# A graph layer with attention and experts: sums cleared in 36 pieces on GpSimd, one root earlier, the first edge weights ahead of a flag

## The diff under test

- The one memset of `zT[:, 0:4]` (128 x 12960) becomes 36 memsets of 128 x 360, and the two waits on it count to 36.
- ScalarE takes the root of the row lengths (`n_norm`) after tile NT - 3, not after the last tile.
- On PE the first edge-network layer `hidden(0)` stands directly behind the first stage, then come the broadcast of the groups' first targets (`first_ps`), the weights of the first two groups (`weights(0)`), and only then the sum for the flag. `weights(0)` gets a wait for the last tile to be read, since it now writes banks that the first stage used.

```diff
+ZERO_COLS = 3 * STRAY_WIN
+assert NZ % ZERO_COLS == 0
+ZERO_PIECES = 4 * (NZ // ZERO_COLS)
...
-            nc.gpsimd.memset(zT[:, 0:4], 0.0).then_inc(S["zeroed"], 1)
-
-            pool.wait_ge(S["zeroed"], 1)
+            for b in range(4):
+                for z in range(0, NZ, ZERO_COLS):
+                    nc.gpsimd.memset(zT[:, b, z:z + ZERO_COLS], 0.0).then_inc(S["zeroed"], 1)
+
+            pool.wait_ge(S["zeroed"], ZERO_PIECES)
...
                 if t % TB == TB - 1 and t // TB + 2 < NODE_TURNS:
                     root(t // TB + 2)
-            act.wait_ge(S["size_ready"], 1)
-            A.activation(n_norm, n_size, ACT.Sqrt, scale=float(D)).then_inc(S["norm_ready"], 1)
+                if t == NT - 3:
+                    act.wait_ge(S["size_ready"], 1)
+                    A.activation(n_norm, n_size, ACT.Sqrt, scale=float(D)).then_inc(S["norm_ready"], 1)
...
-            dve.wait_ge(S["zeroed"], 1)
+            dve.wait_ge(S["zeroed"], ZERO_PIECES)
...
-            pe.wait_ge(S["consts_in"], 16)
-            pe.wait_ge(S["first_row"], 1)
-            T.matmul(ps[:, 7, 0:EG], ones[0:1, :], first_f, start=True, stop=True).then_inc(S["first_ps"], 1)
-
-
             def hidden(i):
...
+            pe.wait_ge(S["later_in"], 16 * 14)
+            hidden(0)
+            pe.wait_ge(S["consts_in"], 16)
+            pe.wait_ge(S["first_row"], 1)
+            T.matmul(ps[:, 7, 0:EG], ones[0:1, :], first_f, start=True, stop=True).then_inc(S["first_ps"], 1)
+            pe.wait_ge(S["scaled"], 1)
+            pe.wait_ge(S["y_sb"], NT)
+            weights(0)
             pe.wait_ge(S["strays_sum"], 1)
             T.matmul(ps[0:1, 6, 0:1], flag_f[:, 0:1], ones[:, 0:1], start=True, stop=True).then_inc(S["flag_ps"], 1)
-            pe.wait_ge(S["later_in"], 16 * 14)
-            hidden(0)
-            pe.wait_ge(S["scaled"], 1)
+            q_input_transposes(0)
             pe.wait_ge(S["flag_ready"], 1)
-            weights(0)
-            q_input_transposes(0)
```

## The computation

```python
xn = _layernorm(x, axis=-1)                      # x: 3125 nodes x 256
x = x + _L0_gnn_ref(xn, ...) + _L0_mix_ref(xn[None], ...)[0]
x = x + _L0_ffn_ref(_layernorm(x, axis=-1)[None], ...)[0]

# _L0_gnn_ref, over 53125 edges sorted by their target node:
y0 = x0 @ lin1_w0 * a * inv_mul                  # one small product for each node
y1 = jnp.einsum('nuc,uv->nvc', x1, lin1_w1) * a[:, :, None] * inv_mul
h = silu(edge_scalars @ fc_w1 / sqrt(8)) * 1.679 # edge network
w = h @ fc_w2 / 8.0
xg0, xg1 = y0[edge_src], y1[edge_src]            # gather of the source rows
mids = ...                                       # w * gathered row * edge attributes
agg = jax.ops.segment_sum(mids, edge_dst, num_segments=n)
```

## The kernel as it stood

| | before |
|---|---|
| time, median of 3 runs | 951.13 us (951.01 to 952.05) |
| the profiled execution: its own time, its span | 950.69 us, 948.7 us |
| busy: PE, DVE, POOL, ACT | 90%, 64%, 53%, 27% of the span |
| chain that ended last, by engine | PE 38%, POOL 37%, issue 13%, DVE 5%, DMA 4% |
| chain that ended last, its largest line | POOL w_sb L392 (the gathers), 35% |

### One profiled run, no edit

The page is one execution under the profiler, slowest core; times in us unless marked ns, Lnnn a source line. Parts: engine busy times, 40 slices in busy tenths (PEclk is TensorE's granted clock), DMA queues, the critical chain, the costliest instruction groups (busy, mean ns, idle before and its releaser), DMA issues.

```text
span 948.7 us, 25299 instructions
## 1 busy us (share of the span) xinstructions
PE 856.0 (90%) x9781; PEld 609.8 (64%) x9781; DVE 607.2 (64%) x1681; ACT 258.7 (27%) x631; POOL 505.8 (53%) x510
## 2 busy tenths in 40 slices
PE   6799999999999879989999887987789999999994
PEld 6577676777667567656665665877335667776663
DVE  8678788887878888877887874232202445544434
ACT  3633233323322353123343311223002211112220
POOL 4277777777777777777777770000453233323211
PEclk9899999999999999999999987555799999999998
DMA  9436563333333333333333334013132333344200
GB/s 302 134 110 173 153 169 111 111 111 105 108 108 110 107 110 105 110 107 111 108 108 109 107 107 141 29 56 117 62 121 89 107 124 122 104 143 143 75 13 9
DMA packets 51155, 105.45 MB, mean 111 GB/s; under 512 B 12721, under 2 KB 32716, under 8 KB 48994
## 3 DMA queue, kind: packets, MB, share of 16 engines
q0 software_dynamic: 24240, 63.37, 23.1%
q1 hardware_dynamic: 24642, 39.20, 12.6%
q10 hardware_dynamic: 2160, 1.35, 0.5%
HBM read 88.48 MB, written 17.90 MB: 112 GB/s over the span
## 4 chain that ended last, share of the span: by engine, by line
PE 38%; POOL 37%; issue 13%; DVE 5%; DMA 4%; ACT 1%; DVEq 0%; POOLq 0%; SPq 0%; ACTq 0%
POOL w_sb L392 35%; PE ps L1366 12%; PE ps L1355 11%; DMA w_sb<-y_dram,idx_sb 3%; PE ps L1301 2%; POOL buf_dram L413 2%; PE ps L1084 2%; PE ps L1319 2%; PE ps L1310 2%; PE ps L1104 2%; PE ps L1137 1%; DVE region L746 1%; PE ps L1346 1%; PE ps L1131 1%; PE ps L1096 1%
## 5 line engine op out<-in xcount | busy, mean ns | idle before, releaser
L392 POOL DMA_INDIRECT w_sb<-y_dram,idx_sb x416 | 404.8, 973 | 154.4 <-issue 122.5
L746 DVE TENSOR_TENSOR region<-ps,w_sb 128x384 f32<-128x384 f32 x416 | 210.1, 546 | 0.0
L1163 PE MATMUL ps<-work,region 128*64 128x24 f32 x2496 | 203.0, 217 | 0.0
L1165 PE MATMUL ps<-work,region 128*64 128x24 f32 x2496 | 200.1, 212 | 0.0
L1165 PEld LDWEIGHTS ps<-work,region 128*64 128x64 f32 x2496 | 182.1, 139 | 0.0
L1163 PEld LDWEIGHTS ps<-work,region 128*64 128x64 f32 x2496 | 181.0, 139 | 0.0
L1160 PE MATMUL ps<-work,region 128*64 128x24 f32 x832 | 118.1, 221 | 42.3 <-DVE region L746 41.0
L1160 PEld LDWEIGHTS ps<-work,region 128*64 128x64 f32 x832 | 82.0, 138 | 86.2 <-DVE region L746 66.9
L1161 PE MATMUL ps<-work,region 128*64 128x72 f32 x832 | 136.8, 247 | 0.0
L742 DVE TENSOR_TENSOR region<-ps,w_sb 128x256 f32<-128x256 f32 x208 | 87.2, 419 | 75.3 <-DMA w_sb<-y_dram,idx_sb 69.4
L1137 PE MATMUL ps<-fc_sb,h_sb 64*128 64x256 f32 x832 | 123.2, 416 | 0.6 <-ACT h_sb L503 0.6
(11 more groups left out here) (186 smaller groups left out, 1136.9 us busy)
## 6 DMA issues: line engine op xcount, KB each, us to landing
w_sb<-in_w SPq DMA_DIRECT2D x8, 1024.0 KB
zT<-in_w SPq DMA_DIRECT2D x8, 1024.0 KB
w_sb<-y_dram,idx_sb POOLq DMA_INDIRECT x416
resid<-in_x SPq DMA_DIRECT2D x5, 640.0 KB, 10.0
y_dram<-region SPq DMA_DIRECT2D x25, 128.0 KB, 1.7
out<-resid SPq DMA_DIRECT2D x5, 640.0 KB, 3.3
buf_dram<-zeros SPq DMA_DIRECT2D x8, 387.0 KB
zT<-buf_dram SPq DMA_DIRECT2D x8, 387.0 KB, 5.2
```

The lines of the kernel that those rows point to most:

```text
L392: pool.indirect_dma_start(xg[:, k, j, :], None, y_dram[:], bass.IndirectOffsetOnAxis(ap=idx_sb[:, g, j:j + 1], axis=0)).then_inc(rows_in[k ...
L746: last = V.tensor_tensor(prod[:, b, j, 128:512].rearrange("p (c a u) -> p c a u", c=3, a=2), bc(w[:, j, 128:256].rearrange("p (a u) -> p a ...
L1163: T.matmul(bank[0:64, c - 1], prod[:, b, j, c * P:c * P + 64], m[:, 0], start=False, stop=(j == GT - 1 and c == 3), skip_group_check=True)
L1165: last = T.matmul(bank[64:128, 3], prod[:, b, j, c * P + 64:(c + 1) * P], m[:, c], start=False, stop=(j == GT - 1 and c == 3), skip_group_ ...
```

## Measured

Change in run time: +0.19%.

| | before | after |
|---|---|---|
| time, median of 21 runs each | 951.45 us (949.63 to 953.70) | 953.36 us (951.13 to 955.75) |
| ratio of after to before | | 1.0019, 95% interval 1.0011 to 1.0028 |
| the profiled execution: its own time, its span | 950.69 us, 948.7 us | 955.75 us, 953.8 us |
| clearing on GpSimd ends | 11.65 us | 13.03 us |
| first gather begins | 39.57 us | 41.36 us |

A forecast was written before the change was run, and what follows sets the result against it. The edge stage was taken to run at GpSimd's pace, so only an earlier first gather pays: 3.0 us less 0.1 us for the root, 951.1 - 2.9 = 948.2 us, range 946.9 to 949.7.

The forecast's parts named there:

- the edge stage goes at GpSimd's pace and the time follows its first gather: Edge stage: gaps between gathers are GpSimd's 0.3 us of issue; only starting the first gather, at 39.57 us, sooner pays.
- the first stage is held up by the memset: First stage: VectorE's 128x5 operation, 0.17 us elsewhere, took 4.14 us, ending at 11.67 us with the 10.90 us memset.
- should get in after one piece: Clearing: with 36 pieces of about 0.3 us each, VectorE's held-up operation starts after one piece.
- gain of up to 4.0 us: First stage: VectorE gains up to 4.0 us by getting in between the pieces of the clearing.
- The rival named beside the forecast: Clearing: pieces leave VectorE no usable gap, 0.1 us overhead each, ending 3 us later; about 953.5 us; slower 0.05.
- 1.9 to 4.0 us comes through, 2.9 us in all: First stage: at least PE's 1.9 us idle is gained, up to 4.0 us; middle 3.0 us, less 0.1 us for the root.
- ran its first tiles at the full granted clock: PE, first stage: more than 1.9 us may come through if its first tiles run faster without the idle gap.
- the root between two tiles costs 0.1 us: ScalarE, first stage: the root of the row lengths, now between two tiles, costs 0.1 us.
- the other two parts keep the products from becoming the new wait when gathers start sooner: Behind the last tile: earlier root and new PE order prevent a product wait; no wait and no gain by themselves.

## Afterwards

### Why the prediction was wrong

The main cause: the 36 pieces of the clearing follow each other with no pause, and VectorE was kept out not until the end of one piece but until the end of all 36. They took 12.28 us where the single memset took 10.90 us, so the operation on VectorE that the first stage waits for, a 128x5 addition, ended at 13.06 us instead of 11.67 us, and everything behind it moved back: the first gather of the edge stage, whose start the time follows, came 1.79 us later, and the kernel took 1.9 us longer. Of the 1.79 us about 1.39 us comes from this wait; 0.28 us more came while PE ran its first tiles at the lower clock, and 0.11 us from ScalarE's root, which now stands ahead of the last tile. With the single memset put back and the rest of the change kept, the kernel took 951.25 us against 951.11 us. With nothing changed but a pause of GpSimd after each piece, that operation took 0.17 us and the kernel 948.70 us against 951.11 us (ratio 0.9969, 0.9953 to 0.9986).

**That the edge stage goes at GpSimd's pace and the time follows its first gather: right.** In the trace of every kernel that was run, no gap between gathers was longer than the 0.3 us that GpSimd needs to issue one. The first gather moved from 39.57 to 41.36 us, 1.79 us, and the median from 951.45 to 953.36 us, 1.9 us.

**That the first stage is held up by the memset: right.** A 128x5 operation that takes 0.17 us elsewhere ended 0.02 us behind the memset before and 0.03 us behind the last piece after. Not every operation of VectorE is held: five row statistics took 1.73 us beside the clearing and 1.71 us after it.

**That with 36 pieces VectorE "should get in after one piece": this step failed, and with it the gain of up to 4.0 us.** It took each piece, being an instruction of its own, for a point at which VectorE can start. The trace after shows pieces of 0.388 us that start every 0.340 us, so a piece is always under way, and the wait was 5.58 us. With a pause only after every ninth piece, a VectorE operation that came in the second piece of a run took 2.75 us instead of 0.41 us and ended with the run; one that came in the first piece after a pause was not held up, nor was the operation directly behind it. That the pauses decide is shown; by what rule VectorE is let in, and why the first piece after a pause lets VectorE by, stays open. The Trainium skill, "SBUF — State Buffer", section "Who interferes with whom", says that VectorE shares a pair of ports with GpSimd, that a tensor_scalar can contend for it when it runs in a two-port mode, and that then whoever issues first has it "for the whole instruction". In which mode the 128x5 operation ran no row here shows. The single memset agrees (4.14 us of wait, ended with it); read as one instruction at a time, the sentence would have let VectorE in after at most 0.39 us, and the 5.58 us of the 36 pieces go against that. The measurement decides.

**The rival named beside the forecast, that the pieces follow each other without a gap that VectorE can use, was what happened**; its time was put at 953.5 us, and 953.36 us was measured. That the two agree so closely is luck, for its steps were off in opposite directions. The overhead of a piece was put at 0.1 us and 3 us in all; it was 12.28 - 10.90 = 1.38 us, 0.04 us a piece, since the pieces overlap. And the 3 us were carried into only 2.4 us of time (953.5 - 951.1), where 1.38 us of clearing became 1.79 us at the first gather. PE's first tile came 1.39 us late, the fourth tile's product 1.67 us late (19.39 us before, 21.06 us after), and the last tile's scaling on ScalarE, whose store releases the first gather, 1.78 us late (36.49 us before, 38.27 us after). Between the first and the fourth tile PE ran at the lower clock. Two rows of the stretch from 19 to 21 us show it, the first of before and the second of after (stretch, its length, busy us and instructions of PE, PE weight loads, DVE, ACT and POOL, granted clock of PE, DMA share, GB/s):

```profile
19.00:21.00 2.00, 2.00 (x18) 1.82 (x17) 2.00 (x7) 1.51 (x6) 0.00 (x0) 0.98 0.88 327
```

```profile
19.00:21.00 2.00, 2.00 (x12) 2.00 (x12) 1.91 (x11) 1.18 (x4) 0.00 (x0) 0.56 0.86 325
```

The granted clock was 0.98 before and 0.56 after, near the lower of its two levels, and PE did 12 matmuls instead of 18 in those 2 us. Most of that is the later start itself. A pair of matmuls that turns a tile takes 0.63 us at the lower level and 0.38 us at the upper one, and the first pair at the upper level (the first row of before, the second of after) began 4.45 us behind the first tile before and 4.73 us behind it after, a difference of 0.28 us:

```profile
19.17 0.38 PE L1096 MATMUL ps<-cst,region 128*128 128x128 f32 x2
```

```profile
20.84 0.38 PE L1102 MATMUL ps<-cst,region 128*128 128x128 f32 x2
```

Why the clock came back a little later stays open. PE had stood idle for 4.17 us ahead of its first tile instead of 1.92 us, but the idle time alone does not order the traces: with the single memset put back PE stood idle for 2.45 us, longer than before, and the upper level was back sooner, 3.45 us behind the first tile.

**That 1.9 to 4.0 us comes through, 2.9 us in all: right in size for a kernel where VectorE gets in, but in part by chance, for 2.9 us was the middle of two bounds less 0.1 us.** With a pause after each piece the first tile began at 11.92 us, 2.80 us sooner than before, and PE, no longer idle ahead of it, ran its first tiles at the full granted clock, as the prediction had allowed. The first row is of before, the other two are of the kernel with the pauses:

```profile
17.00:19.00 2.00, 2.00 (x11) 2.00 (x10) 1.89 (x11) 1.52 (x4) 0.00 (x0) 0.50 1.20 404
```

```profile
12.50:15.00 2.50, 2.19 (x18) 1.99 (x18) 2.46 (x8) 1.95 (x6) 2.19 (x6) 1.00 1.11 342
...
15.14 0.61 PE L1111 MATMUL ps<-wys,region 128*128 128x128 f32 x4
```

So the fourth tile's product began 4.25 us sooner (15.14 us against 19.39 us). But part of that was lost again: the chain that ended last then ran over VectorE, whose operations the clearing slowed until it ended at 17.4 us, and came back to PE only at about 25 us. The first gather came 2.68 us sooner, and the median fell by 2.4 us.

**That the root between two tiles costs 0.1 us: right.** PE's last product of the first stage waits for ScalarE's copy of the last tile, and the root now stands directly ahead of that copy. Before and after:

```profile
34.97 0.62 PE L1104 MATMUL ps<-wys,region 128*128 128x128 f32 x4
...
35.74 0.71 PE L1104 MATMUL ps<-wys,region 128*128 128x128 f32 x4 [0.15 <-ACT region L469]
```

```profile
36.64 0.61 PE L1110 MATMUL ps<-wys,region 128*128 128x128 f32 x4
37.00 0.21 ACT L492 ACTIVATE region<-region 128x25 f32<-128x25 f32 x1
...
37.52 0.71 PE L1110 MATMUL ps<-wys,region 128*128 128x128 f32 x4 [0.27 <-ACT region L474]
```

From the last product but one to the last it is 0.77 us before and 0.88 us after. Every trace with the earlier root has 0.87 to 0.89 us there, every trace with the old one 0.77 to 0.78 us. The time cannot show so little: with the single memset put back and the other two parts kept it was the same as before (ratio 0.9996, 0.9983 to 1.0009).

**That the other two parts keep the products from becoming the new wait when gathers start sooner: they are not needed for it.** With the old order on PE, the old root and a pause after each piece, the first gather came at 36.84 us and no gather waited for products longer than the 0.3 us of issue.

### What to carry to other kernels

Cutting a long GpSimd operation into pieces did not let VectorE in here, because the pieces followed each other without a pause: read from the trace whether a piece begins before the one ahead has ended, and put a wait of GpSimd on its own semaphore between them. When an operation on VectorE has many times its usual duration and ends with another engine's, look for everything that engine has queued behind it, not only for the instruction under way. And where one engine paces a stage, as GpSimd with its gathers does here, what counts is when its first instruction is released: here a clearing that took 5.8 us longer, with pauses, released it 2.7 us sooner, and one that took 1.4 us longer, without them, released it 1.8 us later.

### What was not expected of the hardware

The 36 memsets overlapped on one engine (0.388 us each, one every 0.340 us), and without a pause between them they kept VectorE waiting for 5.58 us, some 16 pieces. A wait of GpSimd on its own semaphore after each piece, which left GpSimd idle for about 0.06 us, ended that: the longest 128x5 operation of the first stage then took 0.487 us instead of 0.171 us. With a pause after every ninth piece only, an operation that came during the first piece after a pause ran at once (0.17 us), and a 128x256 operation directly behind it, which began with the second piece, took 0.57 us and slowed GpSimd's pieces instead (0.43 and 0.54 us for 0.39 us). One that came in the second piece of the next run, with nothing of VectorE's under way, waited for the seven behind it (2.75 us).
